# The first attention of a four-layer model: probabilities turned by DMA instead of TensorE, with part of the rotation on GpSimd

**Profiler page.** The page is one execution under the profiler, slowest core; times in us unless marked ns, Lnnn a source line. Parts: engine busy times, 40 slices in busy tenths (PEclk is TensorE's granted clock), DMA queues, the critical chain, the costliest instruction groups (busy, mean ns, idle before and its releaser), DMA issues.

```text
span 1976.0 us, 29931 instructions
## 1 busy us (share of the span) xinstructions
PE 1828.1 (93%) x10468; PEld 1502.8 (76%) x10468; DVE 1457.8 (74%) x2984; ACT 1046.0 (53%) x2019; POOL 829.6 (42%) x815
## 2 busy tenths in 40 slices
PE   6999999999897999986899999999996999998988
PEld 5888888888776787875687887887875877776755
DVE  6777787777685887774677777767774477787898
ACT  5766666656414544550365555555561177786333
POOL 6554654463453222115334343434225813151762
PEclk9999999999999999997999999999998999999899
DMA  4101101010115989672377868878883100120210
GB/s 161 54 23 54 54 33 54 22 54 22 49 46 101 201 178 194 115 140 79 81 160 152 175 147 175 161 165 154 156 158 114 51 23 22 44 86 1 89 45 22
DMA packets 372115, 188.42 MB, mean 95 GB/s; under 512 B 341632, under 2 KB 351104, under 8 KB 364672
## 3 DMA queue, kind: packets, MB, share of 16 engines
q1 hardware_dynamic: 358144, 165.54, 37.5%
q10 hardware_dynamic: 13824, 20.98, 3.5%
HBM read 97.08 MB, written 5.24 MB: 52 GB/s over the span
## 4 chain that ended last, share of the span: by engine, by line
PE 40%; DVE 15%; ACT 5%; POOL 4%; issue 4%; DMA 3%; ACTq 1%; SPq 1%; POOLq 0%; DVEq 0%
PE ps_t L351 5%; PE ps_s L351 5%; PE ps_t L352 4%; PE ps_t L353 4%; PE ps_s L353 4%; PE ps_s L352 4%; PE ps_o L2147 3%; PE ps_t L2178 3%; DVE l_ab L1587 2%; DVE nmax L1582 2%; PE ps_s L2133 2%; PE ps_o L351 2%; PE ps_o L353 2%; PE ps_o L352 2%; ACT ps_s L1544 2%
## 5 line engine op out<-in xcount | busy, mean ns | idle before, releaser
L1582 DVE TENSOR_REDUCE nmax<-ps_s 128x1 f32<-128x768 f32 x192 | 183.3, 954 | 112.7 <-PE ps_s L353 112.0
L1528 ACT ACTIVATE l_ab<-ps_s,rinv 128x768 f16<-128x768 f32 x192 | 173.0, 901 | 171.1 <-DVE w_int L679 55.5
L1544 ACT ACTIVATE ps_s<-ps_s,nmax 128x768 f32<-128x768 f32 x192 | 167.7, 874 | 167.7 <-DVE nmax L1582 167.1
L351 PE MATMUL ps_s<-l_k_hi,l_q_hi 128*128 128x512 f32 (+3 forms) x512 | 199.8, 390 | 37.4 <-DVE l_ab L1587 34.8
L1587 DVE SCALAR_TENSOR_TENSOR l_ab<-ps_s,rinv,l_ab 128x768 f16<-128x768 f32 x192 | 194.0, 1011 | 22.5 <-ACT l_ab L1528 22.3
L389 POOL TENSOR_TENSOR wo_hi<-raw_big,one 128x512 fp32r<-128x512 f32 (+2 forms) x100 | 102.0, 1020 | 222.8 <-PE ps_t L353 170.7
L352 PE MATMUL ps_s<-l_k_lo,l_q_hi 128*128 128x512 f32 (+3 forms) x512 | 181.4, 354 | 0.0
L353 PE MATMUL ps_s<-l_k_hi,l_q_lo 128*128 128x512 f32 (+3 forms) x512 | 181.0, 354 | 0.0
L351 PE MATMUL ps_o<-l_pt,l_v 128*128 128x256 f16 (+1 forms) x576 | 160.6, 279 | 14.9 <-DMA l_v<-l_vab 8.8
L389 POOL TENSOR_TENSOR wq_hi<-raw_big,one 128x512 fp32r<-128x512 f32 (+1 forms) x100 | 108.4, 1084 | 136.0 <-DMA raw_big<-in_l_wq 85.0
L353 PE MATMUL ps_o<-l_pt,l_v 128*128 128x256 f16 (+1 forms) x576 | 160.0, 278 | 0.0
(11 more groups left out here) (407 smaller groups left out, 5711.6 us busy)
## 6 DMA issues: line engine op xcount, KB each, us to landing
raw_big<-in_l_wq SPq DMA_DIRECT2D x18, 1024.0 KB, 5.2
raw_big<-in_l_wo SPq DMA_DIRECT2D x18, 1024.0 KB, 5.0
w_raw<-in_f_w ACTq DMA_DIRECT2D x32, 256.0 KB, 3.4
raw_big<-in_f_w SPq DMA_DIRECT2D x7, 1024.0 KB, 4.8
raw_kv<-in_l_wkv SPq DMA_DIRECT2D x12, 512.0 KB, 5.8
raw_f<-in_f_w SPq DMA_DIRECT2D x4, 1024.0 KB, 4.8
w_nat<-in_f_w1n ACTq DMA_DIRECT2D x16, 256.0 KB, 3.7
w_nat<-in_f_w2n ACTq DMA_DIRECT2D x16, 256.0 KB, 3.2
```

The costliest lines, as they stand in the source:

```text
L351: pe.matmul(o, a[0], b[0], start=start, stop=False)
L1528: e.activation(sp.ab[:, (k - 1) % 3, 0, :], self.scores_out(k - 1), ACT.Copy, scale=rinv[:, i:i + 1]).then_inc(s_pa, 1)
L1544: e.activation(self.scores_out(k), self.scores_out(k), ACT.Exp, bias=nmax[:, i:i + 1], accum_out=rsum[:, i:i + 1]).then_inc(s_exp, 1)
L1582: e.tensor_reduce(nmax[:, i:i + 1], self.scores_out(k), AX.X, ALU.max, negate=True).then_inc(s_max, 1)
```

**Timings so far.**

| | us |
|---|---|
| median of 3 timed runs | 1977.71 (1975.74 to 1980.68) |
| the profiled execution | 1977.77 |
| its span | 1976.0 |
| PE busy | 1828.1 (93%) |
| DVE busy | 1457.8 (74%) |
| ACT busy | 1046.0 (53%) |
| POOL busy | 829.6 (42%) |
| mean granted TensorE clock | 0.975 |

**Reference program.**

```python
def _L0_xattn_ref(query, key, value, mask, wq, wk, wv, wo, curr_seq_pos):
    ...
    N_Q_HEADS, N_KV_HEADS, D_K, D_V = (32, 8, 128, 128)
    ...
    q = _apply_rope(q, curr_seq_pos)
    k = _apply_rope(k, curr_seq_pos)
    raw = jnp.einsum('bhqd,bhkd->bhqk', q, k) / scale
    masked = raw + mask[:bs, None, curr_seq_pos:curr_seq_pos + sq, :sk]
    attn = jax.nn.softmax(masked, axis=-1)
    out = jnp.einsum('bhqk,bhkd->bhqd', attn, v)
    out = out.transpose((0, 2, 1, 3)).reshape(bs, sq, N_Q_HEADS * D_V)
    return out @ wo
...
        def _ste_quant_rows(a):
            scale = jnp.max(jnp.abs(a), axis=-1, keepdims=True) / 127.0
            scale = jnp.maximum(scale, 1e-08)
            q = jnp.clip(jnp.round(a / scale), -127.0, 127.0) * scale
            return a + jax.lax.stop_gradient(q - a)
...
    x = x + _L0_xattn_ref(_layernorm(x, axis=-1), ctx_4096, ctx_4096, mask_BxSxS2_ff0, L0_xattn_wq, L0_xattn_wk, L0_xattn_wv, L0_xattn_wo, 0)
```

**Modification.** Class `Crossed` becomes `Attention` and all three attentions use it. In the first, mask and maximum, exponential and the two 16-bit parts now work on the scores in PSUM, in one of three banks; probabilities and values are turned by DMA; ACT copies the projected values out of PSUM; the rotation's product with the sine moves from DVE to POOL. The weight rows of the last feed-forward block are issued by SP instead of ACT, with four and two buffers instead of two and one, and DVE works on them a slot later. The diff is cut to its core. The removed lines that come first are methods of the old `Attention`.

```diff
--- before.py
+++ after.py
...
-                s.v = take("v", [P, B, 2 * l.kt, l.hd], F16)
-                s.pt = take("pt", [P, 3, 2, 2 * l.kt, P], F16)
-                s.ab = take("ab", [P, 3, 2, l.keys], F16)
-                s.vs = take("vs", [P, B, l.keys], F32)
-                s.vab = take("vab", [P, B, 2, l.keys], F16)
-                return s
-            s.v = [take("v_hi", [P, B, l.kt, P], F32R), take("v_lo", [P, B, l.kt, P], F32R)]
-            s.pt = [[take(f"pt{i}_{n}", [P, l.kt, SQ], F32R) for n in ("hi", "lo")] for i in range(2)]
-            s.p = take("p", [P, 3, l.keys], F32)
+            s.v = take("v", [P, B, 2 * l.kt, l.hd], F16)
+            s.pt = take("pt", [P, 3, 2, 2 * l.kt, P], F16)
+            s.ab = take("ab", [P, 3, 2, l.keys], F16)
+            s.vs = take("vs", [P, B, l.keys], F32)
+            s.vab = take("vab", [P, B, 2, l.keys], F16)
             if l.rope:
                 s.cos, s.sin = take("cos", [P, SK], F32), take("sin", [P, SK], F32)
...
-            def act(self, e, k):
+            def sp(self, e, k):
                 n = self.step_at(k)
                 if n is not None:
-                    if n >= 2:
-                        e.wait_ge(s_nmax, n - 1)
-                    e.dma_start(w_nat[n % 2][:, :], self.source(n)).then_inc(s_nat[n % 2], 16)
+                    if n >= 4:
+                        e.wait_ge(s_nmax, n - 3)
+                    e.dma_start(w_nat[n % 4][:, :], self.source(n)).then_inc(s_nat[n % 4], 16)
 
...
 
-            def act(self, e, k):
-                p = self.load.get(k - 2)
+            def sp(self, e, k):
+                p = self.load.get(k - 3)
                 if p is not None:
                     e.wait_ge(s_wrnd, p + 1)
-                    e.dma_start(self.target(p), w_int[:, :]).then_inc(s_wout, 16)
+                    e.dma_start(self.target(p), w_int[p % 2][:, :]).then_inc(s_wout[p % 2], 16)
                 p = self.load.get(k)
                 if p is not None:
-                    if p:
-                        e.wait_ge(s_wrnd, p)
-                    e.dma_start(w_raw[:, :], self.source(p)).then_inc(s_wraw, 16)
+                    if p >= 2:
+                        e.wait_ge(s_wrnd, p - 1)
+                    e.dma_start(w_raw[p % 2][:, :], self.source(p)).then_inc(s_wraw[p % 2], 16)
 
...
                     for j in self.ended.get(k - 1, ()):
                         if j.rope is not None:
                             r = j.rope
+                            rb = self.by_batch(j, sp.rb[:, r % 2, :])
+                            e.wait_ge(s_swap, 2 * r + 2)
+                            e.tensor_tensor(rb, rb, self.angles(j, sp.sin), ALU.mult).then_inc(s_rot, 1)
                             e.wait_ge(g_free, self.full(j))
                             e.wait_ge(s_rot, r + 1)
                             e.tensor_tensor(sp.ra[:, r % 2, :], sp.ra[:, r % 2, :], sp.rb[:, r % 2, :], ALU.add)\
                         link(last)
...
-                def turn(k):
-                    e.wait_ge(s_scl[k % 2], (c.tile + k) // 2 + 1)
-                    for m, (k0, nk) in enumerate(l.pieces):
-                        o = take_turn_bank(self.piece[k, m])
-                        for kk in range(nk):
-                            at = self.key_at(k, k0 + kk)
-                            mm = e.transpose(o[:, kk * P:(kk + 1) * P], sp.p[:, k % 3, at:at + P], ident[:, :])
-                        mm.then_inc(s_T, 1)
...
-                def turned_hi(k):
-                    u, qt = k // 2, k % 2
-                    if qt == 0 and u >= 2:
-                        e.wait_ge(s_pv, c.unit + u - 1)
-                    for m, (k0, nk) in enumerate(l.pieces):
-                        p = self.piece[k, m]
-                        e.wait_ge(s_T, c.piece + p + 1)
-                        e.activation(sp.pt[u % 2][0][:, k0:k0 + nk, qt * P:(qt + 1) * P],
-                                     ps_t[p % 2][:, 0:nk * P].rearrange("p (k q) -> p k q", q=P), ACT.Copy).then_inc(s_thi, 1)
...
-                    if 0 <= k - 1 < self.N and k % 2:
-                        e.wait_ge(s_rec, c.tile + k)
-                        pr = sp.p[:, (k - 1) % 3, :]
-                        e.activation(pr, pr, ACT.Copy, scale=rinv[:, (k - 1) % TILES:(k - 1) % TILES + 1]).then_inc(s_scl[0], 1)
...
-                def largest(k):
-                    g, i = k // TILES, k % TILES
-                    b, qt = i // (2 * HG), i % 2
-                    e.wait_ge(s_S, c.tile + k + 1)
-                    if l.rope:
-                        if k >= 3:
-                            e.wait_ge(s_T, self.turned(k - 3))
-                        e.tensor_tensor_reduce(out=sp.p[:, k % 3, :], in0=self.scores_out(k), in1=sp.mask[:, 2 * b + qt, :],
-                                               scale=-1.0, scalar=F32_MAX, op0=ALU.add, op1=ALU.min,
-                                               accum_out=nmax[:, i:i + 1]).then_inc(s_max, 1)
-                    else:
-                        e.tensor_reduce(nmax[:, i:i + 1], self.scores_out(k), AX.X, ALU.max, negate=True).then_inc(s_max, 1)
-
...
-                def turned_lo(k):
-                    u, qt = k // 2, k % 2
-                    for m, (k0, nk) in enumerate(l.pieces):
-                        p = self.piece[k, m]
-                        pt = [a[:, k0:k0 + nk, qt * P:(qt + 1) * P] for a in sp.pt[u % 2]]
-                        e.wait_ge(s_thi, c.piece + p + 1)
-                        e.tensor_tensor(pt[1], ps_t[p % 2][:, 0:nk * P].rearrange("p (k q) -> p k q", q=P),
-                                        pt[0].bitcast(F32), ALU.subtract).then_inc(s_tlo, 1)
...
-                    if 0 <= k - 1 < self.N:
-                        i = (k - 1) % TILES
-                        e.wait_ge(s_exp, c.tile + k)
-                        e.reciprocal(rinv[:, i:i + 1], rsum[:, i:i + 1]).then_inc(s_rec, 1)
-                        if k % 2 == 0:
-                            e.wait_ge(s_rec, c.tile + k)
-                            pr = sp.p[:, (k - 1) % 3, :]
-                            e.tensor_scalar(pr, pr, rinv[:, i:i + 1], None, ALU.mult).then_inc(s_scl[1], 1)
...
             def bank(self, j):
-                return ps_t[(0, 2)[j.n % 2]][:, :]
+                return (ring[3] if self.l.rope else ps_t[0][:, :], ps_t[2][:, :])[j.n % 2]
 
             def scores_out(self, k):
-                return ps_s[:, 2 * (k % 2):2 * (k % 2) + 2, :].rearrange("p a n -> p (a n)")[:, 0:self.l.keys]
+
+                return ring[k % 3] if self.l.rope else ps_s[:, 2 * (k % 2):2 * (k % 2) + 2, :].rearrange("p a n -> p (a n)")[:, 0:self.l.keys]
...
             def cross_probs(self, e, t):
-                n, u = self.c.crossed + t, t // 2
+                n, u = self.c.tile + t, t // 2
                 e.wait_ge(s_pb, n + 1)
                 if u >= 3:
                     e.wait_ge(s_pv, self.c.unit + u - 2)
...
             def sp(self, e):
                 l, c = self.l, self.c
-                for k in range(self.N + 1):
-                    if k:
+                for k in range(self.begin, self.N + 1):
+                    if k > 0:
                         self.cross_probs(e, k - 1)
                     for kv, b in self.sets.get(k - 1, ()):
                         self.cross_values(e, kv, b)
-                    if k < self.N:
+                    if self.maxima:
+                        self.maxima.sp(e, k)
+                    if self.rounding:
+                        self.rounding.sp(e, k)
+                    if 0 <= k < self.N:
                         (self.loads_packed if l.packed else self.loads)(e, k // TILES, k % TILES)
...
+                if l.rope:
+                    if g == s == 0:
+                        next_q(1)
+                        next_kv(1)
+                    if s == 14 and g + 2 < l.groups:
+                        next_q(g + 2)
+                        next_kv(g + 2)
+                    if s == 6:
+                        load(e, "o", None, self.wo[g], ("q", c.q + g + 2) if g + 1 < l.groups else self.raw_before(g))
+                    return
...
+                    if k >= self.depth:
+                        e.wait_ge(s_pb, c.tile + k - self.depth + 1)
+                    mm = passes(e, o[:, 0:SK], q, planes(sp.k, slice(0, hd), b, slice(0, SK)), True, True)
...
                     if 0 <= k - 1 < self.N:
-                        n, i = c.crossed + k - 1, (k - 1) % TILES
+                        n, i = c.tile + k - 1, (k - 1) % TILES
                         e.wait_ge(s_rec, c.tile + k)
                         if n >= 3:
                             e.wait_ge(s_pT[n % 3], 16 * (n // 3))
                         e.activation(sp.ab[:, (k - 1) % 3, 0, :], self.scores_out(k - 1), ACT.Copy,
                                      scale=rinv[:, i:i + 1]).then_inc(s_pa, 1)
                     for j in self.ended.get(k - 1, ()):
-                        if j.kind in "qk":
```

(132 more changed lines are left out.)

293 lines of the change are left out of this document (38 added, 255 removed).

**Estimate beforehand.** The prediction took PE to bound the first attention and summed 71 - 15 - 3 + 10 = 63 us less, from 1977.7 to 1914 us, range 1892 to 1942.

**After the run.** Change in run time: -3.3%.

The changed kernel takes 1913.13 us (median of 4 runs, 1909.78 to 1915.18) against 1979.2 us for the kernel before (median of 4 runs, the three timed ones of above and one of 1981.99 us): a ratio of 0.9665, interval 0.9643 to 0.9688, or 66 us less. The profiled execution took 1909.78 us, with a span of 1908.0 us beside 1976.0 us.

What follows compares the result with a forecast made beforehand.

Steps and rivals of the forecast that it cites:

- 53 us were forecast for the first attention: First attention: 71 us of PE work removed, less 15 us of stalls and 3 us at the stage's end.
- 10 us for the weight rows: Rows issued by SP end ACT's wait for rounded rows: 8 us in the third attention, 2 us in the second.
- PE bounds the first attention: First attention: PE is full, so what leaves PE leaves the time, until another engine's loop is as long.
- the sum had 71: First attention: 56 us for 128 tiles' transposes, 7 for sixteen value jobs, 8 for attention matmuls in 16-bit parts.
- 15 us as stalls: First attention: some 15 of the 71 us return, DVE's chain being as long as PE's 3.3 us a tile.
- 3 us at the end of the stage: End of the first attention: 3 us lost to the landing of a transpose, which takes 4.0 us.
- most of it is covered already: Third attention: of ACT's 55.5 us wait for rounded weight rows, only 8 us counted as gain.
- The path to a slower kernel: First attention at 4.07 instead of 3.83 us a tile: 31 us more, 10 gained elsewhere, about 1999 us; slower 0.04.

**Why the prediction came out on the microsecond, and where its terms were wrong.**

Forecast were 63 us less, 1977.7 to 1914 us; measured were 66 us less, 1979.2 to 1913.1 us. They came from two causes of nearly the same size: 36 us from the first attention and its end, where PE no longer turns the probabilities, and 30 us from the weight rows, which no longer hold ACT up. That the forecast met the time is luck: two errors cancel. 53 us were forecast for the first attention and 36 came, 10 us for the weight rows and 30 came.

**What bounds the kernel.** The forecast said that PE bounds the first attention, so that what leaves PE leaves the time. That was right from the second group of sixteen tiles on, and it is the main cause of the gain there: the change takes the turning of the probabilities from PE, 0.44 us a tile. With four transposes a tile added to PE again, read by nothing, a group went from 57.9 to 62.14 us, of 64.04 before, and the kernel from 1913 to 1941 us. With a third bank for the projections, which takes away PE's waits for one, the stage takes 422.3 us against 486.3: 64 us, where the sum had 71. The sum counted all 128 tiles alike, but the first sixteen gained nothing: 53.7 us before, 53.6 after, 53.1 with three banks. PE was busy only 46.6 of 50 us there before the change. A group in the middle of the stage gained 9.6 us with three banks, where 71 us in eight groups would be 8.9. On this step the Trainium skill, page "TensorE: Matmul & The Clock Gate", Part 4: PE-mode transpose, says that a transpose is a matmul with the identity whose result lands in PSUM and has to be copied out, and gives about 275 ns for one of 16-bit data in a kernel. The trace of the kernel before has a mean of 272 ns for its 32-bit ones, close to that; four of them held PE for 0.35 us, since they overlap.

**What comes back as stalls.** The forecast gave back 15 us as stalls, named DVE's chain for them, and 3 us at the end of the stage for the landing of a transpose. The engine was right, but the stalls were sized too small and the end's loss was put in the wrong place. 21 us were lost where PE waits for one of the two PSUM banks that its projections use in turn: DVE empties it late, since its rotation and sums now stand behind its wait for the exponential of the same slot. With a third bank the kernel took 1892.2 us. POOL's and DVE's whole load was not the limit: PE was full in that kernel with both busier. Part of DVE's lateness came with POOL's new product: with the product with the sine back on DVE, PE's waits for the two banks fell from 17.6 to 11.5 us and the stage was 7.4 us shorter, though the kernel's time was not measurably so. The end lost 5.5 us, and PE's wait there was for normalised rows, 7.4 us in one place, and only 0.3 us for a transpose: the weights of the next block stood behind the last transposes in SP's list, and POOL computes the norm's inverse deviation only after it has split them. With that transfer two slots earlier the stretch from the last mask operation to the last normalisation shrank from 25.6 to 22.6 us, of 20.1 before.

**The weight rows.** ACT waited for rounded weight rows before it could write the probabilities, and the forecast took this wait to go when SP issues the rows, "most of it is covered already, so I count 8 us there, and 2 in the second attention". That it is mostly covered is the step that failed most. Before the change these waits were 55.5 us in the third attention and 67.8 us in the second, each ahead of ACT's part of the probabilities; DVE's part, which frees the scores' banks, stands behind ACT's. With the rows issued by ACT again, with the fewer buffers and the earlier slot of before, the kernel took 1943.1 us: 30 us more. The third attention took 516 and 520 us in the two kernels with the rows on ACT and 497 to 500 us in those with them on SP. In the second attention the gain is not resolved: 270 and 274 us with the rows on ACT, 263 to 270 us with them on SP. Part of the price could be read before: PE waited 20.6 us in the third attention for the second part of the probabilities, and 5.0 us after the change, which is 15.6 of the 20.5 us by which that stage became shorter. How much of the gain is the issuing engine's, and how much the added buffers', was not run.

**The copy of the values** by ACT instead of DVE in the second and third attention was given nothing by the forecast, rightly: undoing it beside the rows moved 1943.1 to 1939.3 us, within the spread of the runs.

**The path to a slower kernel**, a first attention at the third one's period of 4.07 us a tile, did not come: it ran at 3.62 us in the middle of the stage (57.9 / 16). In the middle of the stage DMA's busy share was 0.59 to 0.61 with the transposes on it. From 40 to 475 us PE had one wait of 2.3 us for them in the kernel with three banks, and none in the changed one.

**What to carry to other kernels.**

When work is taken from the engine that bounds a stage, count for each of its buffers when the other engines give it back, by their place in the list and not by their load: here the lack of a third bank, which stood unused, took 21 of 64 us while DVE was idle a fifth of the time. Look whether the engine bounds the whole stage: the first sixteen tiles gained nothing. An issue instruction with a wait in front of it costs its engine that wait; look for an engine on which nothing urgent stands behind such transfers, and look there too. A sum that comes out right says little about its terms until one run has undone each part.

**What the runs showed of the hardware.**

DVE operations with both inputs in SBUF last longer when POOL works at the same time. In the changed kernel 11 of the 32 low parts of the rotated queries met no POOL operation and took 0.67 us each; the 21 that met one took 1.15 us on average. The subtraction that makes the keys' low part, 128 x 512, took 1634 ns on average (90 to 440 us) in the changed kernel, 1030 ns with the product with the sine on DVE, and 785 ns with three banks, though POOL had the product with the sine there too, so that product alone does not decide it; the mask operation, with one input in PSUM, stayed at 692 to 694 ns in all three. One low part of a query in the changed kernel starts at 259.44 us, 0.04 us after a subtraction on POOL of 1.27 us, and lasts 1.78 us. This fits the Trainium skill, page "SBUF — State Buffer", section "Who interferes with whom": a DVE instruction with two SBUF inputs contends with a GpSimd instruction that reads SBUF, over a shared port pair that it calls an exclusive lock. That DVE waits until POOL's whole instruction is done was not tested on its own here.

A transposing DMA holds SP for 1.23 us at least, 1.42 us in the median and up to 5.1 us in the changed kernel, where an ordinary transfer takes it 0.32 us at least, 0.59 us in the median and up to 1.68 us. At the end of the first attention its last eight transposes started 2.1 to 2.5 us apart, as each waits for its tile. A weight transfer behind them in SP's list left 7 us after its buffer was free (477.6 to 484.67 us), while in the kernel before, with no transposes there, the same transfer left at 518.08 us and POOL's idle time ahead of its split was 5.0 us instead of 12.7.

Attention matmuls of 16-bit parts start 0.11 us apart and those of 32-bit parts 0.12 us; the first two 32-bit matmuls after a transpose or after a 16-bit series start 0.32 us apart instead of 0.23, but the first of them starts only 0.03 us after the last of the transposes or of the series.
